# Spreading the first row's preparation over the lead of a fused attention kernel

**Trace summary.** One profiled execution on the slowest core, in us unless ns is written; L12 is line 12 of the kernel. 1 busy time (PEld: TensorE's weight loads), 2 busy tenths in 40 slices (PEclk: granted clock), 3 DMA queues, 4 the chain that ended last, 5 costly groups with the idle time before them and its releaser, 6 DMA issues.

```text
span 1362.1 us, 31375 instructions
## 1 busy us (share of the span) xinstructions
PE 1287.7 (95%) x12608; PEld 377.7 (28%) x12608; DVE 1256.8 (92%) x1308; ACT 1173.9 (86%) x2219; POOL 244.7 (18%) x371
## 2 busy tenths in 40 slices
PE   2689999999999999999999999999999999999997
PEld 1222222222222322223222232232222232222223
DVE  6999998999999999999999999999999999999980
ACT  3079988889999898898999989888999989999996
POOL 5150020304301003201330102130340100000010
PEclk8589999999999998999999999999999999999999
DMA  6333232331332332232332132332143233332100
GB/s 174 63 93 58 53 70 42 84 61 40 95 61 46 69 62 67 66 58 42 85 83 58 43 65 57 65 84 55 35 93 69 43 78 62 60 60 56 35 4 16
DMA packets 70805, 85.57 MB, mean 63 GB/s; under 512 B 23844, under 2 KB 42148, under 8 KB 70660
## 3 DMA queue, kind: packets, MB, share of 16 engines
q1 hardware_dynamic: 64960, 69.38, 25.0%
q0 software_dynamic: 4016, 12.98, 3.3%
q10 hardware_dynamic: 1684, 1.20, 0.3%
HBM read 66.21 MB, written 14.68 MB: 59 GB/s over the span
## 4 chain that ended last, share of the span: by engine, by line
PE 76%; DVE 17%; issue 3%; DMA 1%; ACT 1%; POOL 0%; SPq 0%; POOLq 0%; ACTq 0%
PE psum L848 35%; PE psum L828 21%; DVE neg_max L1113 14%; PE psum L813 14%; PE psum L723 2%; PE psum L857 1%; ACT p_exp L663 1%; PE psum L728 1%; DMA x_all<-in_x 1%; PE psum L773 1%; PE psum L753 1%; DVE ug L1052 1%; PE psum L759 0%; DMA max_k<-k_parts 0%; DVE ties L1008 0%
## 5 line engine op out<-in xcount | busy, mean ns | idle before, releaser
L1113 DVE TENSOR_REDUCE neg_max<-psum 128x1 f32<-128x1024 f32 x1024 | 1176.2, 1213 | 50.6 <-PE psum L813 46.0
L663 ACT ACTIVATE p_exp<-psum 128x512 f32<-128x512 f32 x2048 | 1097.3, 596 | 113.3 <-PE psum L828 67.3
L848 PE MATMUL psum<-p_exp,v_now 128*32 128x256 f32 (+1 forms) x7936 | 651.8, 400 | 1.8 <-ACT p_exp L663 0.6
L813 PE MATMUL psum<-max_k,max_q 48*128 48x512 bf16 x2048 | 411.1, 386 | 34.7 <-DVE neg_max L1113 27.3
L828 PE MATMUL psum<-exp_q,exp_k 50*128 50x512 bf16 x2048 | 424.9, 388 | 8.6 <-ACT p_exp L663 8.3
L848 PEld LDWEIGHTS psum<-p_exp,v_now 128*32 128x32 f32 x7936 | 156.9, 108 | 388.3 <-ACT p_exp L663 324.4
L828 PEld LDWEIGHTS psum<-exp_q,exp_k 50*128 50x128 bf16 x2048 | 110.6, 93 | 445.3 <-ACT p_exp L663 379.6
L813 PEld LDWEIGHTS psum<-max_k,max_q 48*128 48x128 bf16 x2048 | 103.6, 95 | 73.3 <-DVE neg_max L1113 51.9
L515 POOL CAST max_rows<-neg_max 128x16 bf16<-128x16 f32 x64 | 12.6, 197 | 501.5 <-DVE neg_max L1113 501.5
L523 POOL TENSOR_TENSOR ctx_all<-heads_sb,sum_inv 128x128 f32<-128x128 f32 x64 | 25.6, 422 | 221.9 <-DVE sum_inv L1120 221.8
L455 POOL COPY v_now<-v_all 128x256 f32<-128x256 f32 x32 | 13.1, 408 | 238.0 <-PE psum L848 238.0
(11 more groups left out here) (101 smaller groups left out, 365.9 us busy)
## 6 DMA issues: line engine op xcount, KB each, us to landing
max_q<-q_parts SPq DMA_DIRECT2D x62, 192.0 KB
max_q<-q_parts SPq DMA_DIRECT2D x62, 128.0 KB
max_k<-k_parts SPq DMA_DIRECT2D x64, 96.0 KB
exp_q<-q_parts SPq DMA_DIRECT2D x64, 96.0 KB
exp_k<-k_parts SPq DMA_DIRECT2D x64, 96.0 KB
max_k<-k_parts SPq DMA_DIRECT2D x64, 64.0 KB
max_q<-q_parts SPq DMA_DIRECT2D x64, 64.0 KB
exp_q<-q_parts SPq DMA_DIRECT2D x64, 64.0 KB
```

Source lines behind the costliest of these rows:

```text
L663: nc.scalar.activation(p_exp[:, s % 2, j, :], score_bank("score", J * s + j), ACT.Exp, scale=SCALE).then_inc(exp_done, 1)
L813: mm = nc.tensor.matmul(dst[:, c * HQ:(c + 1) * HQ], max_q[64 * c:64 * c + KR, mg % 2, 2 * p + h, q0:q0 + 128], max_k[64 * c:64 * c + KR, ...
L848: last = nc.tensor.matmul(pv_bank[32 * j:32 * j + 32, cols], v_rows, p_exp[:, q % 2, j, cols], start=opens, stop=(half == 1 and t == T - 1 ...
L1113: nc.vector.tensor_reduce(neg_max[:, mu % 2, col:col + 1], max_slot("max", n), AX.X, ALU.max, negate=True).then_inc(ring_free, 1)
```

**Starting point.**

| before | value |
|---|---|
| time, median of 3 runs | 1364.46 us (1362.47 to 1365.93) |
| the profiled execution's own time | 1363.91 us |
| its span in the profile | 1362.1 us |
| busy TensorE / VectorE / ScalarE / GpSimd | 95% / 92% / 86% / 18% |
| chain that ended last, by engine | PE 76%, DVE 17%, issue 3% |
| one maximum L1113: mean duration; its share in the chain when back to back | 1213 ns; 1.13 us |
| maxima in the kernel | 1024, of which 26 in the lead |
| lead's first maximum; slot 0's two maxima over (chain) | 35.22 us; 80.05 us |

**Task.**

```python
# per row b, xn = layernorm(x)
# branch 1
q, k, v = xn @ Wq, xn @ Wk, xn @ Wv
a_dot = softmax(q k^T / sqrt(8)) v
sigma_q = elu(q)
a_mem = (sigma_q @ memory) / (sigma_q @ memory_norm)
branch1 = a_dot * (1 - w) + a_mem * w
# branch 2
logits = relu(mean(xn) @ gw1.T + gb1) @ gw2.T + gb2
gates = softmax(top_k(logits, 2))
# each of q, k, v, o: main + gated experts, factors U, S, V
W_now = Wm + sum_e gate_e * V_e * S_e * U_e
attn = softmax(q k^T * SCALE) v ; branch2 = W_o(attn)
out = x + branch1 + branch2
```

**Change tried.** The one-off pieces of TensorE get keys of (slot, half): each stands behind a maximum's matmuls instead of several ahead of a slot's first. The weights' pieces come three slots earlier, q, k and v of the second branch stand one behind each maximum from slot -5 to -2. The gate steps on VectorE are packed so that they end a slot or more sooner. The scaling of the expert factors `ug` goes from VectorE to ScalarE. On GpSimd the two splits and the memory addition move from ahead of slot 0 to slots 4, 8 and 13 of its program (T is 8).

```diff
--- before.py
+++ after.py
@@ -304,15 +304,17 @@
         POOL = {(0, 7): [("gather", 0)], (1, 7): [("mix", 0)], (4, 0): [("store", 0)], (5, 7): [("split", 0)],
                 (7, 7): [("split", 1)], (12, 0): [("memory", 0)], (12, 3): [("split", 2)], (13, 7): [("split", 3)]}
 
-        T_FIRST = {-13: [("hidden", 0, bank(7))], -12: [("logits", 0, bank(7))], -10: [("memory", 0, bank(0, 2))],
-                   -8: [("memory", 1, bank(0, 2))], -5: [("gates", 0, bank(2))], -3: [("weights", 0, bank(7))],
-                   -2: [("q", 2, bank(0)), ("q", 3, bank(1))],
-                   -1: [("k", 2, bank(2)), ("k", 3, bank(7)), ("v", 2, bank(0)), ("v", 3, bank(1))]}
+        FIRST_BANK = {("hidden", 0): bank(7), ("logits", 0): bank(7), ("memory", 0): bank(0, 2),
+                      ("memory", 1): bank(0, 2), ("gates", 0): bank(2), ("weights", 0): bank(7),
+                      ("q", 2): bank(0), ("q", 3): bank(1), ("k", 2): bank(2), ("k", 3): bank(7),
+                      ("v", 2): bank(0), ("v", 3): bank(1)}
+        T_FIRST = {(-13, 1): ("logits", 0), (-10, 1): ("memory", 0), (-8, 1): ("memory", 1), (-7, 0): ("gates", 0),
+                   (-6, 1): ("weights", 0), (-5, 1): ("q", 2), (-4, 0): ("q", 3), (-4, 1): ("k", 2),
+                   (-3, 0): ("k", 3), (-3, 1): ("v", 2), (-2, 0): ("v", 3)}
         V_FIRST = {-13: [[("hidden", 0)], []], -12: [[("logits", 0)], [("gate", 2)]],
-                   -11: [[("gate", 3)], [("gate", 4)]], -10: [[("memory", 0), ("gate", 5)], [("gate", 6)]],
-                   -9: [[("gate", 7)], [("gate", 8)]], -8: [[("memory", 1), ("gate", 9)], [("gate", 10)]],
-                   -7: [[("gate", 11)], [("gate", 12)]], -6: [[("gate", 13)], []], -5: [[("gates", 0)], []],
-                   -4: [[("ug", 0), ("ug", 1), ("ug", 2), ("ug", 3)], []], -3: [[("weights", 0)], []]}
+                   -11: [[("gate", 3), ("gate", 4)], [("gate", 5), ("gate", 6)]], -10: [[("gate", 7)], [("gate", 8)]],
+                   -9: [[("memory", 0), ("gate", 9)], [("gate", 10)]], -8: [[("gate", 11)], [("gate", 12)]],
+                   -7: [[("memory", 1), ("gate", 13)], [("gates", 0)]], -5: [[("weights", 0)], []]}
 
         def load_rows(eng, dst, at0, parts, runs, done):
             for block, count, part in runs:
@@ -532,9 +534,6 @@
             stage_v(0)
             first_root(slice(T, B * T), 1)
             split_maxima(0)
-            add_memory(0)
-            split(2, 0)
-            split(3, 0)
             for s in range(LAST):
                 u, kt = s // T, s % T
                 b, v = u // RU, u % RU
@@ -544,6 +543,12 @@
                     divide_heads(u // 2 - 1)
                 if kt == 2 and u % 2 == 0 and u // 2 + 1 < NG:
                     stage_v(u // 2 + 1)
+                if s == 4:
+                    split(2, 0)
+                if s == T:
+                    split(3, 0)
+                if s == T + 5:
+                    add_memory(0)
                 for name, part in POOL.get((v, kt), ()):
                     r = row_of(name, b)
                     if r is None:
@@ -650,9 +655,15 @@
             for s in range(FIRST, 0):
                 if s == -11:
                     prepare("gate exp", 0, 0)
-                for name, part, src in T_FIRST.get(s, ()):
+                if s == -6:
+                    act.wait_ge(scale_taken, 1)
+                    for w in range(4):
+                        last = nc.scalar.activation(ug[:, w, :], u_sb[:, w, :], ACT.Identity, scale=gs[:, w:w + 1])
+                    last.then_inc(ug_ready, 1)
+                for h in range(2):
+                    name, part = T_FIRST.get((s, h), ("", 0))
                     if name in TAKE:
-                        empty(name, part, 0, src)
+                        empty(name, part, 0, FIRST_BANK[name, part])
 
             for s in range(LAST):
                 u, kt = s // T, s % T
@@ -863,22 +874,27 @@
                 for h in range(2):
                     prepare(name, h, 0, bank((2 + 2 * n + h) % 8))
             pe.wait_ge(act_took, 8)
+            prepare("hidden", 0, 0, FIRST_BANK["hidden", 0])
+
+            def first_work(s, h):
+
+                if (s, h) not in T_FIRST:
+                    return
+                name, part = T_FIRST[s, h]
+                if (name, part) == ("memory", 1):
+                    taken("memory", 0, 0)
+                elif name == "q":
+                    taken("memory", 1, 0)
+                elif (name, part) == ("k", 2):
+                    taken("gates", 0, 0)
+                elif (name, part) == ("k", 3):
+                    taken("weights", 0, 0)
+                elif name == "v":
+                    taken("q", part, 0)
+                prepare(name, part, 0, FIRST_BANK[name, part])
 
             for s in range(FIRST, END):
                 u, kt = s // T, s % T
-                if s < 0:
-                    for name, part, dst in T_FIRST.get(s, ()):
-                        if (name, part) == ("memory", 1):
-                            taken("memory", 0, 0)
-                        elif name == "q":
-                            taken("memory", 1, 0)
-                        elif (name, part) == ("k", 2):
-                            taken("gates", 0, 0)
-                        elif (name, part) == ("k", 3):
-                            taken("weights", 0, 0)
-                        elif name == "v":
-                            taken("q", part, 0)
-                        prepare(name, part, 0, dst)
                 if s == 0:
                     pe.wait_ge(act_took, ACT_TAKES)
                 if has_scores(s):
@@ -886,6 +902,7 @@
                     scores(s, 1)
                 if has_max(s):
                     maxima(s, 0)
+                first_work(s, 0)
                 if has_scores(s):
                     if kt == K_HEADS and turns_heads(u):
                         score_bank_free("heads", u)
@@ -900,6 +917,7 @@
                     scores(s, 3)
                 if has_max(s):
                     maxima(s, 1)
+                first_work(s, 1)
                 if has_pv(s):
                     pv(s - 1, 1)
                 if kt == K_DVE and placed(D_ROW, u):
@@ -1100,8 +1118,7 @@
 
             def first_work(s, point):
                 for name, part in V_FIRST.get(s, ((), ()))[point]:
-                    src = [dst for n, q, dst in T_FIRST.get(s, ()) if (n, q) == (name, part)]
-                    prepare(name, part, 0, *src)
+                    prepare(name, part, 0, FIRST_BANK.get((name, part)))
 
             def maximum(s, h):
                 n = 2 * (s + LEAD) + h
```

**Estimate beforehand.** VectorE was taken to set the lead's pace. Savings of 3.23 us (ug), most of 2.9 (spreading) and 1.0 (xn), together 7.1, less about 2 of new idle time, net 5.2: 1359.2 us, range 1355.8 to 1363.0.

**After the run.** Change in run time: -0.46%.

| | before | after |
|---|---|---|
| time, median (lowest to highest, 10 runs each) | 1364.02 us (1362.41 to 1365.93) | 1356.47 us (1354.55 to 1361.2) |
| ratio of after to before | | 0.9954, 95% interval 0.9941 to 0.9966 |
| span of the profiled execution | 1362.1 us | 1354.6 us |
| busy TensorE / VectorE / ScalarE / GpSimd | 95 / 92 / 86 / 18% | 95 / 92 / 87 / 18% |
| first maximum of the lead starts | 35.22 us | 35.26 us |

The change makes the kernel 0.46% faster (0.34 to 0.59%): 7.5 us by the medians and by the two spans, about 6.3 us by the ratio. The milestones say where the 7.5 us of the two traces lie: 5.1 by the end of slot 0's maxima (80.05 - 74.94), 1.0 more by the first pv_sb (118.8 - 112.7 = 6.1), 2.1 more by the last one (1350.0 - 1341.8 = 8.2), and 0.7 given back at the very end.

A forecast was written before the change was run, and what follows sets the result against it.

The forecast's parts named there:

- Step 1: Lead: the four scalings of ug, 3.23 us of VectorE, go to an idle ScalarE.
- Step 2: Lead's end: spreading q, k and v covers most of 2.9 us VectorE idle; half-clock pieces add about 2 us idle.
- The price of 1.39 us for a half-clock piece: Lead's end: a projection half at half clock takes 1.39 us; with its maximum's 0.61, 2.0 against VectorE's 1.15.
- Step 3: Slot 0: the two xn operations take 0.68 us instead of 1.70 once GpSimd's splits come later, saving 1.0.
- Step 4: Steady stage after the lead: not altered, so the end loses what the lead loses, net 5.2 us.
- The way to the other side: Moved splits delay splitting unit 2's maxima; slot 16's scores wait several microseconds, clock drops: 1368 us; chance of slower 0.06.

**Why the prediction was right, and where not.**

**Main cause.** VectorE's four scalings of the expert factors (ug) and its two layer-norm operations of slot 0 (xn) ran at the same time as GpSimd's elementwise work, and such of them as met a GpSimd instruction stood until it was done. With GpSimd's work moved alone and nothing else changed, ug went from 3.23 to 0.79 us and the xn of slot 0 from 1.70 to 0.51, and the kernel took 1359.31 us in place of 1364.02 (ratio 0.9966, 0.9954 to 0.9979). The two waits are 2.44 + 1.19 = 3.63 of the 5.15 us by which the whole change shortens the lead (first maximum to the end of slot 0's). With all parts but GpSimd's moves the xn of slot 0 took 2.04 us and the lead 41.78, against 0.51 and 39.68 with them; the kernel took 1360.08 us against 1356.47 (ratios 0.9969 and 0.9954, with overlapping intervals).

**The total.** Forecast were 1359.2 us and a gain of 5.2 us, all in the lead. The measured time was 1356.47 us. By the trace the lead gave 5.1 us (slot 0's maxima over at 74.94 in place of 80.05). The sum of the lead was right, but its largest term had the wrong owner, and 2.4 us came from behind the lead. That the sum held in spite of this is luck: the move to ScalarE takes the waiting of ug off VectorE together with its work, and so the full 3.23 us went, whatever they consisted of.

**Step 1, that 3.23 us of VectorE's own work go to an idle ScalarE: the step that failed.** The time left VectorE, but it was not the cost of the work. ug costs VectorE 0.79 us when GpSimd is quiet; 2.44 us were waiting that the profile counts as busy. With ug kept on VectorE and the rest of the change made, the lead took 39.79 us, against 39.68 with ug on ScalarE, and the kernel took 1357.58 us against 1356.47, with overlapping intervals. The trace of the kernel before held what was needed: the prediction read the same effect out of xn (a median of 340 ns, a maximum of 2160), and did not ask the same of ug, whose 16 operations had a median of 278 ns and a maximum of 2358.

**Step 2, that the spreading saves 2.9 us of VectorE's waiting and costs 2 us of new waiting: near in the sum, wrong in its parts.** Added to the other two parts it shortened the lead from 40.19 to 39.68 us, by 0.5; the forecast was 0.9. The 2.9 us of holes (1.05 and 1.88) did go, and 1.12 us of new waits came for them, 0.45 for the weights (the kernel without the spreading has that one too) and 0.15 to 0.19 at four of the six pieces, where 2 us were forecast. They were not the clock's doing, as the prediction had it. Only the first piece was in part at half clock (1.52 us), and VectorE had no wait for it; the others ran at 1.06 to 1.09 us at full clock and, with 0.32 us for their maximum, were still longer than VectorE's 1.13. The price of 1.39 us for a half-clock piece was also misread: the pair of 2.78 us that it came from had the rise of the clock at 68.0 us inside it, and with GpSimd's work moved alone the same pair, wholly at half clock, took 3.66 us, 1.83 a piece. What the prediction left out is that VectorE also paid for the spreading in other places: its waits for the memory pieces rose from 0.3 to 0.6 us, and with the gate steps packed its busy time in the lead was 37.69 us against 37.11 with neither packing nor spreading. How much the spreading is worth also hangs on when the clock rises: the kernel without it had its q pair wholly at full clock (1.93 us), and with the 2.78 us of the kernel before the 0.5 would be about 1.4 (an estimate, from VectorE's wait there of 0.16 us against 1.05). By the medians the spreading is worth 1.8 us (1358.25 without, 1356.47 with), which these runs don't resolve. On its own it shortened the lead by 4.26 us, 2.44 of them because it set ug ahead of GpSimd's addition, and 1.19 because the xn of slot 0 happened to fall between two splits.

**Step 3, that the two xn of slot 0 fall from 1.70 to 0.68 us: right in kind, a little more in size.** They took 0.51 with GpSimd's work moved and 2.04 without.

**Step 4, that the end loses what the lead loses: 2.4 us short.** From slot 0's maxima to the first group of heads that leaves PSUM (pv_sb) the change gave 1.0 us more; over the eight profiled kernels this stretch took 37.8 to 40.4 us, so this is inside their spread. After slot 0 TensorE ran at half clock in both kernels, but for 5.0 us before (until 85.1) and 2.9 us after (until 77.8). Windows of the kernel before and of the kernel after show it in the clock's column:

```profile
80.00:84.00 4.00, 3.91 (x22) 0.64 (x22) 4.00 (x5) 1.88 (x4) 3.92 (x3) 0.50 0.56 179
```

```profile
76.00:80.00 4.00, 4.00 (x34) 0.72 (x28) 3.48 (x6) 1.95 (x5) 0.00 (x0) 0.78 0.03 8
```

The rest came from the steady stage, which both kernels run with the same matmuls. TensorE's clock fell there once a row or so. Windows of the kernel before, then of the kernel after:

```profile
196.00:200.00 4.00, 1.56 (x16) 0.37 (x14) 4.00 (x4) 3.29 (x8) 3.92 (x2) 1.00 0.54 147
...
201.20:208.00 6.80, 6.67 (x40) 1.80 (x42) 5.06 (x8) 3.91 (x8) 1.58 (x5) 0.50 0.44 124
...
525.40:532.30 6.90, 6.46 (x36) 1.07 (x38) 6.21 (x9) 3.13 (x7) 3.38 (x5) 0.51 0.45 129
```

```profile
193.80:197.20 3.40, 3.40 (x22) 0.54 (x16) 3.40 (x6) 1.09 (x2) 2.23 (x5) 0.51 0.44 112
...
518.10:521.50 3.40, 3.40 (x20) 0.41 (x12) 3.40 (x6) 1.09 (x2) 2.42 (x5) 0.50 0.42 104
...
842.40:845.80 3.40, 3.40 (x18) 0.47 (x20) 3.40 (x5) 0.46 (x2) 2.93 (x5) 0.50 0.38 93
```

Before, two stretches of 6.8 us at half clock; after, three of 3.4. From the first pv_sb to the last that is 1231.2 us against 1229.1. This cannot be put down to the change: over the eight profiled kernels the time at half clock in that stretch goes from 6.8 to 23.9 us, and the time from first to last pv_sb from 1228.5 to 1234.4; the longest is the one with 23.9, while the one with 6.8 took 1229.5 and those with 10.2 took 1228.5 and 1229.1. The mean clock of the changed kernel's own runs goes from 0.975 (1360.48 and 1361.2 us) to 0.981 (1356.14). So about 2 us of the 7.5 are how the clock fell in the two executions compared. The ratio of all executions, worth 6.3 us, is nearer to the 5.1 + 1.0 of the first stretches, while the medians lie 7.5 apart; whether the change makes short stretches at half clock likelier is left open.

**The way to the other side, that the split of the maxima for unit 2 is held up: it did not come.** GpSimd did both splits without a break and reached that split at 100.04 us, and no wait of TensorE for it is in the chain from 90 to 115 us. A split with its stores took 9.5 us (81.08 to 90.61), not the 7 that the prediction reckoned, and the two filled all the time between the splits of the maxima at 80.64 and 100.04 us.

**What to carry to other kernels.**

When an operation of VectorE looks dear, compare its longest duration with its median over the kernel before you move or drop it, and look at what GpSimd does at the same moment: a wait for GpSimd's instruction is shown as VectorE's busy time, not as idle. Three remedies did the same here (another engine for the operation, another time for it, another time for GpSimd), and their gains did not add, since it is one meeting that they avoid. And where a stage goes from one engine's pace to another's, spreading a block can fill the first engine's hole and still leave nearly the same time on the second: here 1.38 us a step against 1.13.

**What the runs showed of the hardware.**

The same meeting is in the steady stage too, in both kernels (medians 1726 and 1727 ns), and for operations with only 64 elements. The tile view of ties, two steps of the gate network that compare logits, in the kernel before (ns, min/median/max):

```profile
L1008 DVE TENSOR_TENSOR ties<-logits x4: 203/1726/1731, 42.0 to 846.5; 1x64 f32<-1x64 f32 x4
L1010 DVE TENSOR_TENSOR ties<-ties,before x4: 203/1018/1021, 44.1 to 849.3; 1x64 f32<-1x64 f32 x4
```

In the lead, where GpSimd is quiet, they take 203 ns. In the steady stage they fall beside the next row's split. VectorE's timeline, and GpSimd's, of the kernel before:

```profile
194.13 1.73 DVE L1008 TENSOR_TENSOR ties<-logits 1x64 f32<-1x64 f32 x1
...
196.92 1.02 DVE L1010 TENSOR_TENSOR ties<-ties,before 1x64 f32<-1x64 f32 x1
```

```profile
193.65 2.13 POOL L469 TENSOR_TENSOR rest<-full,part_hi 128x1024 f32<-128x1024 f32 x1
195.74 2.12 POOL L470 TENSOR_TENSOR part_mid<-full,part_hi 128x1024 bf16<-128x1024 f32 x1
```

The first ends at 195.86 us, with GpSimd's at 195.78; the second at 197.94, with GpSimd's at 197.86. GpSimd's own operations took 2.12 to 2.14 us each, with or without VectorE beside them. These are two-input operations; the Trainium skill, "SBUF — State Buffer", section "Who interferes with whom", names VectorE instructions with two SBUF inputs as the other kind that contends with a GpSimd instruction that reads SBUF, and the trace agrees. In this stretch TensorE was busy for 1.56 of 4.00 us (196 to 200), with waits of 0.97 and 1.47 us for VectorE's maxima, and at 201.2 its clock fell to half. That the meeting brings the fall is not shown: at the fourth row's gate, from 846.5 us, the same kernel had the same waits of TensorE (0.97 and 1.48 us) and no fall followed. No run here moved these steps.
